# The opening of a Perceiver block in float32: order of the query weights, the last key's products, the value weights and the output bias

## The chip, the cores and the metric

One Trainium2 chip, one core. The metric is the device time of one execution in microseconds (us), the median of the runs shown. A profiled execution of the same kernel gives a trace in which time runs from the first instruction of the span.

TensorE (PE) does the matrix products and the transposes, VectorE (DVE) and ScalarE (ACT) the elementwise work, GpSimd (POOL) some of it too, and SyncE (SP) issues most of the DMAs. The engines run on their own queues, each in the order of its program, and meet at semaphores.

## The reference, cut to what matters

`x` is 32 batches of 32 tokens of 512; the context is 32 batches of 257 rows of 512. The block adds three parts to `x` one after the other: cross attention with 16 heads (keys and values from the context), a retention layer, and a feed-forward layer on quantised weights. Only the first part and its start bear on the change:

```python
x = x + xattn(layernorm(x), ctx, ctx, mask, W_q, b_q, W_k, b_k, W_v, b_v, W_o, b_o)
x = x + attn(layernorm(x), ...)
x = x + ffn(layernorm(x), ...)

def xattn(q, k, v, mask, W_q, b_q, W_k, b_k, W_v, b_v, W_o, b_o):
    Q, K, V = heads(q @ W_q + b_q), heads(k @ W_k + b_k), heads(v @ W_v + b_v)
    p = softmax(where(mask == 0, -1e9, Q @ K.T / sqrt(32)))
    return merge(p @ V) @ W_o + b_o
```

## The kernel before

All arrays are float32. A float32 product is made of three products of rounded parts: each operand is split into a high part (the rounded copy, made by ACT) and a low part (what is left, made by DVE or POOL), and `product` (lines 228 to 234) issues for each of the four chunks of 128 inputs high times high, high times low and low times high, so twelve matmuls for one output of 128 by 512.

**The opening** runs up to the attention. The 1024 tokens are eight tiles of 128 (`X`, T = 8). For each tile DVE takes mean and variance (`measure_x`, two tiles at a time as their DMA lands), POOL takes the reciprocal deviation (`invert_deviation`), DVE normalises (`scale_x`, into one of the two buffers of `xn`), PE transposes (`turn_x`, into bank 0 or 1), ACT writes the high part of the transposed tile (`x_high`) and DVE the low part (`x_low`). Four tiles make one half of `xT`. The queries are eight products on PE, four output groups for each half (`project_queries`, n = 0 to 7); ACT adds the bias and keeps each (`keep_queries`, into `qT`).

Weights come in through the two buffers of `stage`: the value weights (`w_xv`, number 1) in `stage[1]`, the query weights (`w_xq`, number 0) in `stage[0]`, then the key weights (`w_xk`, number 2) in `stage[0]` again. `split_weight(n)` makes the two parts of number n, on ACT the high and on DVE the low one. The query weights are split in halves by input chunk: chunks 2 and 3 by ACT (line 771) and POOL (line 1028), chunks 0 and 1 by ACT (line 773) and DVE (line 1206).

The value of the context's last key (number 256 of 0 to 256) is made for all 32 batches at once, in plain float32 from `stage[1]` (`project_last`, four matmuls of 32 by 512 into bank 3, line 383). ACT copies it out (`vlast`), SP stores it, and each batch reads its part back (`load_last`).

PE's order in the opening is: transposes 0 and 1, last key 0, transpose 2, last key 1, transpose 3, last keys 2 and 3, then queries 0, transposes 4 and 5, queries 1, transposes 6 and 7, queries 2 to 7. A wait for all of the query weights' low parts stands before queries 0.

SP's queue in the opening: tokens 0 to 3 (two DMAs), value weights, query weights; when the query weights have landed, tokens 4 to 7; then the key weights and the first batch's context. The small inputs (`small`: three biases of 2 KB, the output bias spread over 128 partitions, 256 KB, and the mask four times, 32.1 KB each) are issued by ACT's queue, behind the identity matrix and the last key's inputs.

**The attention** runs over 32 batches (`sequence`): keys, values, scores on PE, the mask and row maximum on DVE, the exponentials on ACT, and the mixing of batch b - 1 between the products of batch b. DVE splits the context of batch b + 1 (`split_context`) within batch b, into one of two buffers; PE waits for that ahead of the keys. POOL picks the queries of each batch out of `qT` (`pick_queries`) and, beside that, loads and quantises the weights of the feed-forward layer (`load_chunk`, `pass_chunk`, `quantise_chunk`); ACT sums the magnitudes of a chunk in `sum_magnitudes`.

**The output bias** `b_xo` is added to all of `X` by one POOL instruction (line 1034, 128 by 4096). It stands in the opening, behind the last `scale_x`; DVE waits for it (`residual_biased`, line 1230) after the opening and before its first `sequence`, so ahead of `split_context(1, 1)`, since the bias row lies where the attention writes.

## Time and profile before

| what | value |
|---|---|
| median of 3 runs | 737.05 us (736.45 to 737.53) |
| the profiled execution | 737.45 us |
| its span, first to last instruction | 735.6 us |
| PE busy | 708.3 us, 96% of the span |
| DVE, ACT, POOL busy | 400.3, 323.1 and 222.3 us |
| first query product on PE | 20.20 us |
| first key product on PE (opening over) | 44.65 us |

In the rows further down, a row of the timeline gives start, duration, engine, line, operation, output and inputs with their shapes, and how many instructions are merged in it; the bracket at the end is the engine's idle time just before and what ended it. A row of the chain gives start, share of time in us, and what ran or was waited for.

### The profile page before, as it was taken

What the parts mean: (1) busy time and instruction counts of PE and PEld (TensorE: products, weight loads), DVE (VectorE), ACT (ScalarE), POOL (GpSimd) and SP (SyncE); (2) the same over time, 40 slices, a digit from 0 to 9 for tenths busy, and PEclk for the clock granted to TensorE, in tenths of its full rate; (3) what the DMA queues carried; (4) which work ended last, traced back from release to release, by engine and by line L of the source; (5) the groups of instructions that cost most, each with busy time, mean ns of one, the idle gap of its engine ahead of it and who ended that gap; (6) DMA issues with size and microseconds to landing.
All of it is one profiled execution on the core that took longest, in us unless ns stands there. A gap on an engine that the chain in (4) does not pass through costs nothing.

```text
span 735.6 us, 18479 instructions
## 1 busy us (share of the span) xinstructions
PE 708.3 (96%) x7349; PEld 574.0 (78%) x7364; DVE 400.3 (54%) x1081; ACT 323.1 (44%) x695; POOL 222.3 (30%) x176
## 2 busy tenths in 40 slices
PE   4999999999999999999999999999998999999987
PEld 1788888888888888888988988877776667766743
DVE  4843333333575255255253333357567888897786
ACT  3525556555444444443443543555325324433434
POOL 2610001000896655655550000001223342233120
PEclk9999999999999999999999999999999999999999
DMA  7241433433123222222112112435101022102201
GB/s 246 105 175 39 144 103 109 146 99 112 32 92 117 92 75 69 99 69 68 49 33 64 32 32 65 159 130 193 52 1 29 8 51 50 26 24 51 44 1 44
DMA packets 49353, 57.48 MB, mean 78 GB/s; under 512 B 17809, under 2 KB 38545, under 8 KB 48049
## 3 DMA queue, kind: packets, MB, share of 16 engines
q1 hardware_dynamic: 44560, 39.85, 17.7%
q0 software_dynamic: 3328, 16.78, 6.5%
q10 hardware_dynamic: 1440, 0.53, 0.3%
q8 instruction: 15, 0.25, 0.1%
q14 instruction: 10, 0.07, 0.0%
HBM read 51.19 MB, written 2.16 MB: 73 GB/s over the span
## 4 chain that ended last, share of the span: by engine, by line
PE 88%; DVE 5%; DMA 2%; issue 2%; ACT 1%; SPq 0%; POOL 0%; DVEq 0%; ACTq 0%
PE bank L232 68%; PE bank L447 4%; PE bank L608 3%; PE bank L461 3%; PE bank L438 3%; PE bank L647 2%; DMA stage<-in_w_xq 2%; PE bank L568 1%; PE bank L555 1%; PE bank L543 1%; DMA stage<-in_w_xo 1%; DVE s_sb L1416 1%; DVE h_max L1423 1%; DVE h_sb L1400 1%; PE bank L469 0%
## 5 line engine op out<-in xcount | busy, mean ns | idle before, releaser
L232 PE MATMUL bank<-ctx_high,wk_high 128*128 128x258 f32 x512 | 147.4, 288 | 0.2 <-ACT kT L798 0.2
L232 PE MATMUL bank<-ctx_low,wk_high 128*128 128x258 f32 x512 | 144.6, 282 | 0.0
L232 PE MATMUL bank<-ctx_high,wk_low 128*128 128x258 f32 x512 | 144.1, 282 | 0.0
L232 PEld LDWEIGHTS bank<-ctx_high,wk_high 128*128 128x128 f32 x512 | 96.8, 189 | 13.9 <-issue 13.4
L232 PE MATMUL bank<-wv_high,ctx_high 128*128 128x512 f32 x256 | 105.9, 414 | 0.0
L808 ACT ACTIVATE vals<-bank 128x512 f32<-128x512 f32 x64 | 38.2, 598 | 144.2 <-PE bank L232 144.2
L232 PE MATMUL bank<-wv_low,ctx_high 128*128 128x512 f32 x256 | 101.2, 395 | 0.0
L232 PE MATMUL bank<-wv_high,ctx_low 128*128 128x512 f32 x256 | 100.9, 394 | 0.0
L232 PEld LDWEIGHTS bank<-ctx_low,wk_high 128*128 128x128 f32 x512 | 96.7, 189 | 0.0
L232 PEld LDWEIGHTS bank<-ctx_high,wk_low 128*128 128x128 f32 x512 | 96.4, 188 | 0.0
L798 ACT ACTIVATE kT<-bank,bxk 128x257 f32<-128x257 f32 x128 | 60.2, 472 | 57.0 <-PE bank L232 56.8
L803 ACT ACTIVATE probs<-probs,nmax 128x257 f32<-128x257 f32 x128 | 64.0, 503 | 34.4 <-DVE nmax L1237 34.4
L1257 DVE TENSOR_TENSOR o_sb<-last_part,bank 128x128 f32<-128x128 f32 x32 | 9.2, 288 | 122.6 <-PE bank L461 122.5
L1042 POOL COPY qs<-qT 128x128 f32<-128x128 f32 (+1 forms) x32 | 10.0, 314 | 160.3 <-PE bank L438 150.9
L1082 POOL TENSOR_SCALAR stage<-stage 128x2048 f32<-128x2048 f32 x8 | 57.1, 7141 | 0.7
L232 PEld LDWEIGHTS bank<-wv_high,ctx_low 128*128 128x128 f32 x256 | 48.1, 188 | 11.3
L232 PEld LDWEIGHTS bank<-wv_low,ctx_high 128*128 128x128 f32 x256 | 48.3, 188 | 8.5
L232 PEld LDWEIGHTS bank<-wv_high,ctx_high 128*128 128x128 f32 x256 | 48.2, 188 | 8.5
L1237 DVE CUSTOM_DVE_ANT_0 probs<-bank,mbias 128x257 f32<-128x257 f32 x128 | 47.6, 422 | 7.9 <-issue 7.9
L1267 DVE TENSOR_TENSOR OT<-bank,bxv 128x128 f32 (+1 forms) x32 | 9.3, 292 | 77.6 <-PE bank L469 77.5
L1190 DVE CAST ctx_high<-raw 128x1032 fp32r<-128x1032 f32 x32 | 45.9, 1434 | 1.8 <-DMA raw<-in_ctx_t 1.8
L1053 POOL DMA_DIRECT2D stage<-in_w x16 | 13.1, 820 | 106.8 <-ACT stage L834 104.9
(218 smaller groups left out, 1397.8 us busy)
## 6 DMA issues: line engine op xcount, KB each, us to landing
raw<-in_ctx_t SPq DMA_DIRECT2D x32, 514.0 KB, 4.0
stage<-in_w POOLq DMA_DIRECT2D x16, 1024.0 KB, 5.9
X<-in_x SPq DMA_DIRECT2D x4, 512.0 KB, 4.2
v_last<-last_values SPq DMA_DIRECT2D x32, 64.0 KB
out<-X SPq DMA_DIRECT2D x8, 256.0 KB, 2.3
stage<-in_w_xv SPq DMA_DIRECT2D x1, 1024.0 KB, 10.3
stage<-in_w_xq SPq DMA_DIRECT2D x1, 1024.0 KB, 12.6
stage<-in_w_xk SPq DMA_DIRECT2D x1, 1024.0 KB, 5.7
```

The source lines that it names most:

```text
L232: last = pe.matmul(to, left(i, c), right(j, c), start=(c == 0 and i + j == 0), stop=(c == C - 1 and i == 1))
L438: last = pe.matmul(bank[4 + g][S * place:S * (place + 1), 0:KEYS], qs[par][rows, g, :], kT[rows, g, :], start=True, stop=True)
L447: last = pe.transpose(bank[4 + half][:, g * P:(g + 1) * P], probs[:, g, half * P:(half + 1) * P], idf[:, :])
L461: last = pe.matmul(bank[3][DH * j:DH * (j + 1), g * DH:(g + 1) * DH], pT[:, half, g, j * S:(j + 1) * S], vals[:, par, half, h * DH:(h + 1) ...
L608: last = pe.matmul(bank[UP_BANK[n]][:, :], yqT[:, c, :], w1q[:, c, n * 512:(n + 1) * 512], start=(c == 0), stop=(c == C - 1))
L647: last = pe.matmul(bank[to][:, :], hqT[:, f, :], w2q[:, f, :], start=(f == 0), stop=(f == FC - 1))
L798: act.activation(kT[:, m, :], bank[m % 3][:, 0:KEYS], ACT.Identity, bias=bxk[:, m:m + 1]).then_inc(keys_kept, 1)
L803: act.activation(probs[:, g, :], probs[:, g, :], ACT.Exp, bias=nmax[:, g:g + 1], scale=-1.0, accum_out=rowsum[:, g:g + 1]).then_inc(exps_r ...
L808: act.activation(vals[:, par, half, :], bank[1 + half][:, :], ACT.Copy).then_inc(values_kept, 1)
L1082: pool.tensor_scalar(at, at, ROUND, 1.0, ALU.subtract, ALU.min).then_inc(ffn_step, 1)
L1190: dve.tensor_copy(high[:, :, :], raw[:, :, :]).then_inc(context_high, 1)
L1237: dve.tensor_tensor_reduce(out=probs[:, g, :], in0=bank[4 + g][:, 0:KEYS], in1=mbias[:, :], scale=-SCALE, scalar=BIG, op0=ALU.add, op1=ALU ...
```

## The change

- ACT no longer issues the small inputs; SP does, right behind the query weights and ahead of tokens 4 to 7.
- The query weights are split by columns: four parts of 128 output columns over all four input chunks, ACT the high and DVE the low part of each. Queries n of the first half wait for part n only. POOL takes no part.
- The transposes use three banks in turn instead of two. PE does transposes 0 to 3, queries 0 and 1, the last key's four matmuls, transposes 4 and 5, queries 2, transposes 6 and 7, queries 3 to 7.
- The value weights are split right behind the query weights, on ACT and on DVE, and so ahead of the mask, `measure_x(2)` and `measure_x(3)` on DVE.
- DVE measures tokens 2 and 3 ahead of `scale_x(0)`.
- POOL adds the output bias behind the first two `pick_queries`, and so behind all eight query groups. DVE's wait for it stays where it was.

```diff
--- before.py
+++ after.py
@@ -166,7 +166,7 @@
             [sem(f"x{k}_landed") for k in range(T // 2)], sem("ident_landed"), sem("small_landed"))
         stage_landed = [sem("stage0_landed"), sem("stage1_landed")]
         weights_high, weights_low = sem("weights_high"), sem("weights_low")
-        lastT_landed, wxq_rest_high, wxq_rest_low = sem("lastT_landed"), sem("wxq_rest_high"), sem("wxq_rest_low")
+        lastT_landed, wxq_high, wxq_low = sem("lastT_landed"), sem("wxq_high"), sem("wxq_low")
         placed_landed = {"v": sem("v_landed"), "g": sem("g_landed")}
         placed_high, placed_low, b1_landed = sem("placed_high"), sem("placed_low"), sem("b1_landed")
         inputs_set, exponents_set, residual_biased = sem("inputs_set"), sem("exponents_set"), sem("residual_biased")
@@ -270,8 +270,6 @@
             def load_weight(n):
                 if n >= 2:
                     sp.wait_ge(weights_low, n - 1)
-                    if n == 2:
-                        sp.wait_ge(wxq_rest_low, 1)
                     if n == 3:
                         sp.wait_ge(last_projected, 1)
                 sp.dma_start(stage[n % 2][:, :, :], chunked(staged_weights[n][0])).then_inc(stage_landed[n % 2], 16)
@@ -285,6 +283,8 @@
             load_tokens(1)
             load_weight(1)
             load_weight(0)
+            for dst, src in small:
+                sp.dma_start(dst, src).then_inc(small_landed, 16)
             staged_ready(sp, 0)
             load_tokens(2)
             load_tokens(3)
@@ -364,16 +364,18 @@
 
             def turn_x(t):
                 pe.wait_ge(x_scaled, t + 1)
-                if t >= 2:
-                    pe.wait_ge(xT_low, t - 1)
+                if t >= 3:
+                    pe.wait_ge(xT_low, t - 2)
                 for c in range(C):
-                    last = pe.transpose(bank[t % 2][:, c * P:(c + 1) * P], xn[:, t % 2, c * P:(c + 1) * P], idf[:, :])
+                    last = pe.transpose(bank[t % 3][:, c * P:(c + 1) * P], xn[:, t % 2, c * P:(c + 1) * P], idf[:, :])
                 last.then_inc(x_turned, 1)
 
             def project_queries(n):
                 half, g = n // C, n % C
                 if g == 0:
                     pe.wait_ge(xT_low, (half + 1) * C)
+                if half == 0:
+                    pe.wait_ge(*((wxq_low, g + 1) if g < C - 1 else (weights_low, 1)))
                 if n >= C:
                     pe.wait_ge(q_kept, n - C + 1)
                 product(pe, bank[4 + n % 4][:, :], lambda i, c: wxq[i][:, c, g * P:(g + 1) * P],
@@ -387,21 +389,19 @@
             pe.wait_ge(ident_landed, 16)
             turn_x(0)
             turn_x(1)
+            turn_x(2)
+            turn_x(3)
+            project_queries(0)
+            project_queries(1)
             pe.wait_ge(lastT_landed, 16)
             staged_ready(pe, 1)
-            project_last(0)
-            turn_x(2)
-            project_last(1)
-            turn_x(3)
-            project_last(2)
-            project_last(3)
-            pe.wait_ge(weights_low, 1)
-            pe.wait_ge(wxq_rest_low, 1)
-            for k in range(2):
-                project_queries(k)
-                turn_x(4 + 2 * k)
-                turn_x(5 + 2 * k)
+            for c in range(C):
+                project_last(c)
+            turn_x(4)
+            turn_x(5)
             project_queries(2)
+            turn_x(6)
+            turn_x(7)
             project_queries(3)
             project_queries(4)
             project_queries(5)
@@ -747,8 +747,6 @@
         def _(act):
             act.dma_start(idf[:, :], ident).then_inc(ident_landed, 16)
             act.dma_start(lastT[:, :, :], last_t.rearrange("c p b -> p c b")).then_inc(lastT_landed, 16)
-            for dst, src in small:
-                act.dma_start(dst, src).then_inc(small_landed, 16)
 
             def split_weight(n):
                 staged_ready(act, n)
@@ -756,7 +754,7 @@
 
             def x_high(t):
                 act.wait_ge(x_turned, t + 1)
-                act.activation(xT[t // C][0][:, :, t % C * P:(t % C + 1) * P], bank[t % 2][:, :].rearrange("p (c n) -> p c n", c=C),
+                act.activation(xT[t // C][0][:, :, t % C * P:(t % C + 1) * P], bank[t % 3][:, :].rearrange("p (c n) -> p c n", c=C),
                                ACT.Copy).then_inc(xT_high, 1)
 
             def keep_queries(n):
@@ -765,13 +763,19 @@
                 act.activation(qT[half][:, g, :], bank[4 + n % 4][:, :], ACT.Identity,
                                bias=bxq[:, g:g + 1]).then_inc(q_kept, 1)
 
-            x_high(0)
-            x_high(1)
+            for t in range(C):
+                x_high(t)
             staged_ready(act, 0)
-            act.activation(wxq[0][:, 2:4, :], stage[0][:, 2:4, :], ACT.Copy).then_inc(wxq_rest_high, 1)
-            x_high(2)
-            act.activation(wxq[0][:, 0:2, :], stage[0][:, 0:2, :], ACT.Copy).then_inc(weights_high, 1)
-            x_high(3)
+            for g in range(C):
+                part = slice(g * P, (g + 1) * P)
+                act.activation(wxq[0][:, :, part], stage[0][:, :, part], ACT.Copy).then_inc(
+                    wxq_high if g < C - 1 else weights_high, 1)
+            split_weight(1)
+            act.wait_ge(small_landed, 16 * len(small))
+            keep_queries(0)
+            keep_queries(1)
+            x_high(4)
+            x_high(5)
             act.wait_ge(last_projected, 1)
             for g in range(C):
                 to = vlast[0:B, :].rearrange("b (j g w) -> b g j w", j=HG, g=C)[:, g, :, :]
@@ -779,13 +783,9 @@
                 act.activation(to[:, g:HG, :], of[:, 0:HG - g, :], ACT.Copy).then_inc(last_kept, 1)
                 if g:
                     act.activation(to[:, 0:g, :], of[:, HG - g:HG, :], ACT.Copy).then_inc(last_kept, 1)
-            act.wait_ge(small_landed, 16 * len(small))
-            for k in range(2):
-                keep_queries(k)
-                x_high(4 + 2 * k)
-                x_high(5 + 2 * k)
-            split_weight(1)
             keep_queries(2)
+            x_high(6)
+            x_high(7)
             keep_queries(3)
             split_weight(2)
             keep_queries(4)
@@ -1023,16 +1023,8 @@
                 pool.tensor_tensor(rs[:, 0:n], ve[:, 0:n], minus_half[:, 0:n], ALU.pow).then_inc(rstd, 1)
 
             for k in range(T // 2):
-                if k == 2:
-                    pool.wait_ge(wxq_rest_high, 1)
-                    pool.tensor_tensor(wxq[1][:, 2:4, :], stage[0][:, 2:4, :], wxq[0][:, 2:4, :].bitcast(F32),
-                                       ALU.subtract).then_inc(wxq_rest_low, 1)
                 part = [v[:, 2 * k:2 * k + 2] for v in x_norm]
                 invert_deviation(part, eps_ln, 2, 2 * k + 2, x_moments, x_veps, x_rstd, k)
-            pool.wait_ge(small_landed, 16 * len(small))
-            pool.wait_ge(x_scaled, T)
-            pool.tensor_tensor(X[:, :, :], X[:, :, :], row_xo[:, :].unsqueeze(1).broadcast_to([P, T, D]),
-                               ALU.add).then_inc(residual_biased, 1)
             pool.wait_ge(q_kept, 2 * C)
 
             def pick_queries(b, par, half):
@@ -1089,6 +1081,10 @@
 
             pick_queries(0, 0, 0)
             pick_queries(1, 1, 0)
+            pool.wait_ge(small_landed, 16 * len(small))
+            pool.wait_ge(x_scaled, T)
+            pool.tensor_tensor(X[:, :, :], X[:, :, :], row_xo[:, :].unsqueeze(1).broadcast_to([P, T, D]),
+                               ALU.add).then_inc(residual_biased, 1)
             pool.wait_ge(weights_low, 3)
             pool.wait_ge(last_projected, 1)
             load_chunk(0)
@@ -1179,7 +1175,7 @@
             def x_low(t):
                 dve.wait_ge(xT_high, t + 1)
                 high, low = [part[:, :, t % C * P:(t % C + 1) * P] for part in xT[t // C]]
-                dve.tensor_tensor(low, bank[t % 2][:, :].rearrange("p (c n) -> p c n", c=C),
+                dve.tensor_tensor(low, bank[t % 3][:, :].rearrange("p (c n) -> p c n", c=C),
                                   high.bitcast(F32), ALU.subtract).then_inc(xT_low, 1)
 
             def split_context(b, par):
@@ -1194,18 +1190,20 @@
 
             dve.memset(raw[:, :, KEYS:KPAD], 0.0).then_inc(inputs_set, 1)
             measure_x(0)
+            measure_x(1)
             scale_x(0)
-            measure_x(1)
             scale_x(1)
+            scale_x(2)
             x_low(0)
-            scale_x(2)
-            x_low(1)
             scale_x(3)
-            x_low(2)
-            dve.wait_ge(weights_high, 1)
-            dve.tensor_tensor(wxq[1][:, 0:2, :], stage[0][:, 0:2, :], wxq[0][:, 0:2, :].bitcast(F32),
-                              ALU.subtract).then_inc(weights_low, 1)
-            x_low(3)
+            for t in range(1, C):
+                x_low(t)
+            for g in range(C):
+                part = slice(g * P, (g + 1) * P)
+                dve.wait_ge(*((wxq_high, g + 1) if g < C - 1 else (weights_high, 1)))
+                dve.tensor_tensor(wxq[1][:, :, part], stage[0][:, :, part], wxq[0][:, :, part].bitcast(F32),
+                                  ALU.subtract).then_inc(wxq_low if g < C - 1 else weights_low, 1)
+            split_weight(1)
             dve.wait_ge(small_landed, 16 * len(small))
             dve.wait_ge(ident_landed, 16)
             dve.tensor_scalar(mbias_early[:, :], mask_i[:, :], 0, MASKED, ALU.is_equal, ALU.mult).then_inc(inputs_set, 1)
@@ -1220,7 +1218,6 @@
             scale_x(7)
             x_low(6)
             x_low(7)
-            split_weight(1)
             split_weight(2)
             dve.wait_ge(q_projected, C)
             split_context(0, 0)
```

## Rows read from the trace of the kernel before

**Rows 1.** The page, chain that ended last: shares of the span by engine
```profile
PE 88%; DVE 5%; DMA 2%; issue 2%; ACT 1%; SPq 0%; POOL 0%; DVEq 0%; ACTq 0%
```

**Rows 2.** Chain in order of time, from 0 to 80 us: start, share, what
```profile
2.31 12.55 DMA stage<-in_w_xq
...
14.88 1.06 ACT wxq_high L771
...
19.38 0.68 DVE xT_low L1182
...
70.47 5.96 PE bank L232 x48
```

**Rows 3.** Timeline of PE in the opening; L370 transposes, L383 last key, L232 queries
```profile
8.33 1.09 PE L370 MATMUL bank<-idf,xn 128*128 128x128 f32 x4 [8.33 <-DVE xn L1176]
...
12.17 1.89 PE L383 MATMUL bank<-stage,lastT 128*32 128x512 f32 x2 [0.95 <-DMA stage<-in_w_xv]
...
15.03 1.92 PE L383 MATMUL bank<-stage,lastT 128*32 128x512 f32 x2
...
17.55 1.90 PE L383 MATMUL bank<-stage,lastT 128*32 128x512 f32 x4
20.20 0.47 PE L232 MATMUL bank<-xT_high,wxq_high 128*128 128x512 f32 x1 [0.75 <-DVE xT_low L1182]
...
23.72 1.11 PE L370 MATMUL bank<-idf,xn 128*128 128x128 f32 x8 [0.54 <-DVE xn L1176]
```

**Rows 4.** Timelines of DVE and ACT, the first token tile
```profile
4.96 1.29 DVE L1166 BATCH_NORM_STATS2 x_stats<-X 128x6 f32<-128x512 f32 x2 [4.08 <-DMA X<-in_x]
6.16 0.30 DVE L1169 BATCH_NORM_AGGREGATE x_moments<-x_stats 128x2 f32<-128x6 f32 x2
7.64 0.55 DVE L1176 TENSOR_SCALAR xn<-X,x_moments,x_rstd 128x512 f32<-128x512 f32 x1 [1.18 <-POOL x_rstd L1023]
...
9.46 0.60 ACT L759 ACTIVATE xT_high<-bank 128x512 fp32r<-128x512 f32 x1 [2.04 <-PE bank L370]
...
10.09 0.69 DVE L1182 TENSOR_TENSOR xT_low<-bank,xT_high 128x512 fp32r<-128x512 f32 x1
```

**Rows 5.** Busy by stretch; the last three columns: granted clock, DMA share, GB/s
```profile
12.00:13.50 1.50, 1.33 (x2) 0.18 (x2) 1.03 (x2) 0.00 (x0) 0.00 (x0) 1.00 0.71 249
2.00:13.00 11.00, 3.04 (x10) 1.61 (x10) 6.26 (x14) 2.48 (x3) 2.03 (x4) 1.00 0.97 323
```

**Rows 6.** DMA issues: tile, queue, count, KB each, us from issue to landing
```profile
stage<-in_w_xq SPq DMA_DIRECT2D x1, 1024.0 KB, 12.6
...
row_xo<-in_b_xo ACTq DMA_DIRECT2D x1, 256.0 KB, 7.2
...
mask_i<-in_mask ACTq DMA_DIRECT2D x4, 32.1 KB, 7.2
```

**Rows 7.** Timelines of POOL and DVE: the output bias and the weights' low parts
```profile
27.39 9.05 POOL L1034 TENSOR_TENSOR X<-X,row_xo 128x4096 f32<-128x4096 f32 x1 [2.71 <-DVE xn L1176]
...
31.12 7.47 DVE L1159 TENSOR_TENSOR wv_low<-stage,wv_high 128x2048 fp32r<-128x2048 f32 x1 [1.01 <-ACT wv_high L755]
...
38.52 2.28 DVE L1159 TENSOR_TENSOR wk_low<-stage,wk_high 128x2048 fp32r<-128x2048 f32 x1
```

**Rows 8.** Timelines of PE, ACT, POOL and DVE from the opening into the attention
```profile
44.65 0.28 PE L232 MATMUL bank<-ctx_high,wk_high 128*128 128x258 f32 x1
44.85 0.69 ACT L765 ACTIVATE qT<-bank,bxq 128x512 f32<-128x512 f32 x1 [2.03 <-PE bank L232]
...
45.60 0.53 POOL L1042 COPY qs<-qT 128x128 f32<-128x128 f32 x2 [9.16 <-ACT qT L765]
...
46.91 0.70 DVE L1190 CAST ctx_high<-raw 128x1032 fp32r<-128x1032 f32 x1 [1.76 <-DMA raw<-in_ctx_t]
47.64 1.24 DVE L1192 TENSOR_TENSOR ctx_low<-raw,ctx_high 128x1032 fp32r<-128x1032 f32 x1
...
56.68 0.39 PE L232 MATMUL bank<-ctx_high,wk_high 128*128 128x258 f32 x1
...
69.66 1.91 ACT L834 ACTIVATE stage<-stage 128x2048 f32<-128x2048 f32 x1
```

## The prediction

> **What bounds the kernel now.** I read the page's chain first: it is PE for 88% of the span [rows 1], so a change in the opening is worth only what it moves the first key product, which stands at 44.65 us [rows 8], and what it costs PE afterwards. The chain in order of time says what holds the opening: the query weights' DMA until 14.88, then their split, then the low part of token tile 3, which stands behind that split on DVE and ends at 20.06 [rows 2]. The timeline of PE shows queries 0 starting at 20.20 right behind that [rows 3]. From there on PE has one more gap, 0.54 us ahead of transposes 4 and 5 [rows 3]. So PE's opening is two pieces: the start at 20.20, and 24.45 us of work and that gap up to 44.65. The same rows show that the last key's matmuls and transposes 0 to 3 lie before 20.20, in time in which PE would have waited anyway. The change starts the queries earlier, but puts the last key's matmuls behind them.
>
> **The earlier start of the queries.** Two things must be there: the four token tiles and the first column part of the weights.
>
> Tiles. The first pair's moments end at 6.16 + 0.30 = 6.46; POOL's reciprocal lets DVE scale at 7.64 [rows 4]. In that gap the second pair's statistics (1.5 us by the first pair's 4.96 to 6.46) now run, so tile 0 is scaled at about 8.05, 0.4 later, and PE's transposes start 0.69 after that as before (7.64 to 8.33), at 8.75. With three banks the four transposes can follow each other: 4 x 1.09 [rows 3] gives 13.15. ACT's high part adds 0.04 + 0.60, DVE's low part 0.03 + 0.69 [rows 4]: tile 3 is whole at 14.5.
>
> Weights. They landed at 14.88, 12.6 us after issue [rows 6]. The small inputs that shared the transfers until then now come behind: 256 KB + 4 x 32.1 KB [rows 6] and three biases, 0.39 MB. At the 323 GB/s that all queues moved from 2 to 13 us [rows 5] that is 1.2 us, so 13.7. A part has 512 elements per partition: on ACT about 0.60, as a tile's high part of that size [rows 4]; on DVE 0.65, from 1.24 for 1032 [rows 8] and 2.28 for 2048 elements [rows 7]. ACT is free of tile 3 at 13.8 and ready with part 0 at 14.4; DVE follows tile 3 and is done at 15.2. Queries 0 start at 15.25, 4.95 earlier. Parts 1 to 3 take 0.65 each and a product lasts 24.45/8, under 3 us, so none is waited for. Bounds: if the weights land no earlier, 14.88 + 0.60 + 0.65 and handovers give 16.2, 0.95 later; if they land earlier still, tile 3 holds the start at about 15.2.
>
> **What comes back onto PE.** The last key's four matmuls: the second two took 1.90 [rows 3], so 3.8 us, now between queries 1 and transposes 4. The gap of 0.54 goes: PE comes to transpose 4 at 15.25 + 2 x 2.7 + 3.8 = 24.45, while DVE, after the value weights' low part (2.28 without POOL beside it [rows 7]) at about 20.2, the mask and two pairs of statistics at 1.5 each, has scaled tile 4 at about 24.2. The cover is under 0.3 us; each us that DVE is later costs a us less this, unless PE is late itself. (A product is 2.7: 24.45 less 0.54 and two pairs of transposes at 1.11 [rows 3], over 8.) Together: 4.95 - 3.8 + 0.54 = 1.7 us gained.
>
> **TensorE's clock.** The granted clock is printed as 1.00 for all stretches [rows 5], but the durations show both levels: two records of the last key took 1.89 and 1.92 us at 12.17 and 15.03, four took 1.90 at 17.55, and four transposes 1.09 at 8.33 against 1.11 for eight at 23.72 [rows 3]. So PE ran at 1.2 GHz until about 17.0 and at 2.4 GHz from there, before any query. The slow work was in waiting time. After the change the queries start at 15.25 with only transposes before them, unbroken from 8.75 to 13.15, and 2.1 us of waiting. Bound from below: those transposes bring the rise, no loss. From above: the rise came 4.8 us after PE's unbroken work began (12.17 to 17.0); counted from 15.25 that is 4.8 us at half speed, 2.4 us lost. I take 1.9: of those 4.8 us plain matmuls were 1.89 + 1.92 = 3.8, and the transposes at 8.33 had not brought a rise, so the nearest row is that of the matmuls; 3.8 us at half speed lose 1.9.
>
> The trace cannot tell whether transposes count. The Trainium skill ("TensorE: Matmul & The Clock Gate", Part 4: PE-mode transpose) says that in transpose mode the engine does not count as busy in the way that raises the clock; by that the sum has the 1.9 or more and not 0. That transposes do run at double speed once the clock is up, this trace shows.
>
> **The output bias on POOL.** It takes 9.05 us [rows 7]. In the opening it cost PE nothing: DVE's value weights took 7.47 beside it against 2.28 for the key weights alone, but even so the key weights were ready at 40.80 [rows 7], 3.85 ahead of 44.65. That this delay goes is worth nothing, then. In its new place it starts when POOL has picked two batches: the last queries are kept at 45.54, the picks run 45.60 to 46.13 [rows 8], so it ends at 46.15 + 9.05 = 55.2 by the old times. DVE waits for it, and queued behind that wait is the split of context 1, which took 0.70 + 1.24, 46.91 to 48.88 [rows 8]. Now it runs 55.25 to 57.2. PE waits for it ahead of the keys of batch 1, which started at 56.68 [rows 8]: a new stall of 0.6 us, whatever the opening's length, since both ends move with the last query. Bounds 0.4 to 0.9. Next on DVE, the mask of batch 0 is late by as much as PE is. The context of batch 2 is issued when that split is done, 8 us later than before; PE wants it split at 70.47 [rows 2], so with 13 us left for a load and a 1.94 us split I cost it at nothing. POOL's first two chunk loads come 9 us later, at about 55; ACT sums the first at 69.66 [rows 8], also nothing. If that cover were gone, each us would hold ACT and with it the values.
>
> **Moves at no cost.** ACT loses eight DMA issues ahead of its table load, but its first work waits for PE until 9.46 [rows 4]. SP gains them while it would wait for the query weights. Tokens 4 to 7 are issued as those land and come behind 0.39 MB, 1.2 us; DVE wants them at 20.8. The small inputs land near 15, wanted at 18 by ACT's first bias. The last key's copies move from 19.5 to about 26; SP's load behind them waits for the split of context 0 anyway.
>
> **Sum.** -1.7 + 1.9 + 0.6 = +0.8 us. On the profiled 737.45 (span 735.6 and 1.85 around it) that is 738.25; that execution lies 0.40 over the median of 737.05, so the forecast is 737.8, its own range 737.0 to 738.6.
>
> **The rivals.** One: the clock is up when the queries start. For it: the transposes become 4.4 us of unbroken work, almost the 4.8 after which it rose. Against it: the waiting of 2.1 us behind them, and that the transposes from 8.33 on had brought nothing. Then -1.7 + 0 + 0.6 = -1.1, 735.95; with the stall at its lower bound and the start a little earlier, up to -1.6. Two, the slower side: the query weights' last packets are not held by the small inputs. For it: from 12 to 13.5 the DMA share had already fallen to 0.71 [rows 5], yet the landing came at 14.88. Then the start moves by 0.95 and the sum is +1.75, 738.8; with the clock's upper bound +2.25, 739.3. It decides from a landing at about 14.6 on, 0.9 after the forecast's 13.7: there the start is 0.7 later and the sum passes +1.5. Three: the new stall does not show, because POOL's addition gets through faster without DVE beside it; then each case is 0.6 lower. Against it: DVE's value weights end 2.1 us after POOL's addition [rows 7], so DVE seems to have waited for POOL and not POOL for DVE.
>
> **How the numbers follow.** A measurement of this kernel tells about 0.2%, 1.5 us, from no change. Forecast 0.45, the clock up 0.33, the late landing 0.22. Faster by over 0.2% are near half of the second case and a little of the third rival: 0.19. Slower by over 0.2%: two thirds of the late landing and an eighth of the forecast: 0.20. Within: 0.61. Signs are mixed, so the range goes from rival one with its bounds, 735.6, to rival two, 739.2.
>
> **What would show it.** Queries 0 at 15.2 to 15.3 on PE (16.2 by rival two, with the weights' landing at 14.6 or later). The twelve matmuls of queries 0 at about 0.45 us from start to start, twice the 2.7/12 of the rest: the clock's loss is half the time that this lasts; by rival one they run at 0.23 from the first on. The last key's four at 3.8 us without a gap behind them. POOL's addition for 9 us right behind the picks, DVE idle during it, and PE with a gap near 0.6 ahead of the keys of batch 1, released by DVE's low part of the context. The forecast is wrong if PE waits for tile 4 behind the last key, if the first key product moves by more than 2 us either way, or if the context of batch 2 holds PE at all.

## The result, and the profile after

| | before | after |
|---|---|---|
| median, 8 runs each | 736.76 us | 738.86 us (737.18 to 739.18) |
| after over before | | 1.0019, 95% interval 1.001 to 1.0028 |
| profiled execution, its span | 737.45, 735.6 us | 739.0, 737.2 us |
| queries 0 start on PE | 20.20 | 14.94 |
| first key product, batch 0 | 44.65 | 45.18 |
| first key product, batch 1 | 56.68 | 57.77 |

The change makes the kernel slower by 0.19%, some 1.4 us by the ratio; the two medians lie 2.10 apart (the forecast was 0.8, in a range of 735.6 to 739.2). The queries start 5.26 us earlier and the opening still ends 0.53 later. The timeline of PE in the opening after the change (columns as in the rows of before; L370 transposes, L232 queries, L385 last key):

```profile
8.76 4.07 PE L370 MATMUL bank<-idf,xn 128*128 128x128 f32 x16 [8.76 <-DVE xn L1172]
14.94 0.77 PE L232 MATMUL bank<-xT_high,wxq_high 128*128 128x512 f32 x1 [2.10 <-DVE wxq_low L1204]
...
15.50 0.63 PE L232 MATMUL bank<-xT_low,wxq_high 128*128 128x512 f32 x1
15.93 0.63 PE L232 MATMUL bank<-xT_high,wxq_low 128*128 128x512 f32 x1
...
21.05 0.43 PE L232 MATMUL bank<-xT_high,wxq_low 128*128 128x512 f32 x1
21.32 0.39 PE L232 MATMUL bank<-xT_high,wxq_high 128*128 128x512 f32 x1
21.55 0.39 PE L232 MATMUL bank<-xT_low,wxq_high 128*128 128x512 f32 x1
...
23.45 3.62 PE L385 MATMUL bank<-stage,lastT 128*32 128x512 f32 x8
27.00 1.09 PE L370 MATMUL bank<-idf,xn 128*128 128x128 f32 x8
```

What to see: the query matmuls start 0.43 us apart up to 21.05 and 0.23 apart from 21.32. So the clock stood at the lower of its two levels until about 21.1. Queries 0 and 1 take 8.51 us (14.94 to 23.45). Behind the last key there is no gap; transposes 4 and 5 follow at once, where PE idled 0.54 before [rows 3].

The timeline from the opening into the attention, all engines:

```profile
45.18 0.28 PE L232 MATMUL bank<-ctx_high,wk_high 128*128 128x258 f32 x1
...
46.63 9.03 POOL L1086 TENSOR_TENSOR X<-X,row_xo 128x4096 f32<-128x4096 f32 x1
...
55.74 0.70 DVE L1186 CAST ctx_high<-raw 128x1032 fp32r<-128x1032 f32 x1 [10.06 <-POOL X L1086]
56.48 1.23 DVE L1188 TENSOR_TENSOR ctx_low<-raw,ctx_high 128x1032 fp32r<-128x1032 f32 x1
...
57.77 0.39 PE L232 MATMUL bank<-ctx_high,wk_high 128*128 128x258 f32 x1 [0.48 <-DVE ctx_low L1188]
```

DVE idles for 10 us until POOL is through, splits context 1, and PE waits for that. Batch 1's keys follow batch 0's by 12.59 us, against 12.03 before [rows 8].

So 1.09 us were lost by 57.77. The end of the span is 1.55 later. Most of the rest appears at one step of the tail, where SP issues the turn of a quantised tile (`yq`, written by DVE). Before, then after:

```profile
647.07 1.37 DVE L1393 TENSOR_SCALAR yq<-y_sb 128x512 bf16<-128x512 f32 x1
648.51 1.20 SPq L349 DMA_TRANSPOSE yqT<-yq  x1
```
```profile
648.28 1.37 DVE L1390 TENSOR_SCALAR yq<-y_sb 128x512 bf16<-128x512 f32 x1
650.15 1.19 SPq L349 DMA_TRANSPOSE yqT<-yq  x1
```

SP issued 0.07 us after DVE's end (648.44) before the change and 0.50 after it (649.65) now: 0.43 us that the prediction had no term for.

### The profile page after: what moved, and what is told of

Its sections match the earlier page's. It is cut to its first block, busy times and chain, and to the rows that moved or that the text cites. A ratio compares the mean times of both kernels' runs of the same rounds, so it can differ in the third digit from the quotient of the medians.

```text
span 737.2 us, 18481 instructions
## 1 busy us (share of the span) xinstructions
PE 709.6 (96%) x7349; PEld 576.5 (78%) x7364; DVE 395.7 (54%) x1084; ACT 323.1 (44%) x697; POOL 220.1 (30%) x175
## 3 DMA queue, kind: packets, MB, share of 16 engines
HBM read 51.19 MB, written 2.16 MB: 72 GB/s over the span
## 4 chain that ended last, share of the span: by engine, by line
PE 83%; DVE 6%; issue 5%; DMA 2%; ACT 2%; POOL 2%; SPq 0%; DVEq 0%; ACTq 0%; POOLq 0%
PE bank L232 63%; PE bank L447 4%; PE bank L608 3%; PE bank L461 3%; PE bank L438 3%; PE bank L647 2%; POOL X L1086 1%; PE bank L568 1%; DMA stage<-in_w_xo 1%; PE bank L555 1%; DMA X<-in_x 1%; PE bank L543 1%; DVE s_sb L1413 1%; DVE h_max L1420 1%; DVE h_sb L1397 1%
## 5 line engine op out<-in xcount | busy, mean ns | idle before, releaser
L232 PE MATMUL bank<-ctx_high,wk_high 128*128 128x258 f32 x512 | 147.4, 288 | 0.7 <-DVE ctx_low L1188 0.5
L232 PE MATMUL bank<-ctx_low,wk_high 128*128 128x258 f32 x512 | 144.6, 282 | 0.0
L232 PE MATMUL bank<-ctx_high,wk_low 128*128 128x258 f32 x512 | 144.1, 281 | 0.0
L232 PEld LDWEIGHTS bank<-ctx_high,wk_high 128*128 128x128 f32 x512 | 96.8, 189 | 14.3 <-issue 12.9
L232 PE MATMUL bank<-wv_high,ctx_high 128*128 128x512 f32 x256 | 105.9, 414 | 0.0
L232 PE MATMUL bank<-wv_low,ctx_high 128*128 128x512 f32 x256 | 101.2, 395 | 0.0
L232 PE MATMUL bank<-wv_high,ctx_low 128*128 128x512 f32 x256 | 100.9, 394 | 0.0
L232 PEld LDWEIGHTS bank<-ctx_low,wk_high 128*128 128x128 f32 x512 | 96.7, 189 | 0.0
L232 PEld LDWEIGHTS bank<-ctx_high,wk_low 128*128 128x128 f32 x512 | 96.4, 188 | 0.0
L232 PEld LDWEIGHTS bank<-wv_high,ctx_low 128*128 128x128 f32 x256 | 48.1, 188 | 11.3
L232 PEld LDWEIGHTS bank<-wv_high,ctx_high 128*128 128x128 f32 x256 | 48.2, 188 | 8.6
L232 PEld LDWEIGHTS bank<-wv_low,ctx_high 128*128 128x128 f32 x256 | 48.3, 189 | 8.4
```

The source lines that it names most:

```text
L232: last = pe.matmul(to, left(i, c), right(j, c), start=(c == 0 and i + j == 0), stop=(c == C - 1 and i == 1))
```

## The experiments

Ratios are against the kernel before, run on the same chip; the changed kernel itself is at 1.0019. Line numbers are each kernel's own.

**last_ahead: the last key ahead of the queries again**

```diff
             turn_x(3)
+            pe.wait_ge(lastT_landed, 16)
+            staged_ready(pe, 1)
+            for c in range(C):
+                project_last(c)
             project_queries(0)
             project_queries(1)
-            pe.wait_ge(lastT_landed, 16)
-            staged_ready(pe, 1)
-            for c in range(C):
-                project_last(c)
```

> The changed kernel with one part undone: the last key's four matmuls stand ahead of queries 0 again. Theory (the clock): in the changed kernel queries 0 and most of queries 1 ran at the low clock, 14.94 to 21.1, because only transposes stood before them. Here the last key takes the slow stretch, from 12.9 on, at 1.9 us each until the clock is up, so queries 0 start at about 19 and run at 2.7 us a group from the first; the first key product comes at about 43.5, 1.7 earlier than the 45.18 of the changed kernel, and the total falls by as much. Rival (the order alone, the clock has no part): the last key takes 3.6 us, queries 0 start at about 16.6, and as the same work stands on PE in either order the first key product stays at 45.2.

Measured: ratio 0.9983 (0.9974 to 0.9992), median 735.57. Timeline of PE:

```profile
8.74 4.07 PE L370 MATMUL bank<-idf,xn 128*128 128x128 f32 x16 [8.74 <-DVE xn L1172]
12.73 4.69 PE L385 MATMUL bank<-stage,lastT 128*32 128x512 f32 x8
17.36 0.50 PE L232 MATMUL bank<-xT_high,wxq_high 128*128 128x512 f32 x1
...
41.51 0.28 PE L232 MATMUL bank<-ctx_high,wk_high 128*128 128x258 f32 x1
```

The last key takes 4.69 us, not the 6.1 that the theory left for it (12.9 to 19), since the clock came up within it; queries 0 start at 17.36 and run at full speed, and the first key product comes 3.67 earlier than in the changed kernel, twice the 1.7 expected. Theory and rival had both left out that the last key now fills the 2.10 us in which PE waited ahead of the queries. That is 2.1 of the 3.67. The rest is the clock: queries 0 and 1 take about 2.8 less, the last key 1.0 more, and 0.2 go to a gap in front of transpose 4. So this run does not part the order from the clock by itself; the next two do. This one edit turns the loss into a gain.

**warm_matmul and warm_transpose: PE kept busy ahead of the queries**

```diff
             pe.wait_ge(ident_landed, 16)
+            def warm(n):
+                for _ in range(n):
+                    pe.matmul(bank[7][:, 0:P], idf[:, :], idf[:, :], start=True, stop=True)
+            warm(10)
             turn_x(0)
             turn_x(1)
+            warm(2)
             turn_x(2)
+            warm(2)
             turn_x(3)
+            warm(8)
```

warm_transpose has `pe.transpose(bank[7][:, 0:P], idf[:, :], idf[:, :])` instead, 16, 4, 4 and 14 of them.

> The changed kernel with plain float32 matmuls of the identity added on PE, ten ahead of the first transpose and two, two and eight between and behind the transposes, into a bank that is written over later; the result does not depend on them. Theory (the clock): the clock is up before queries 0, whose twelve matmuls then start 0.23 us apart; two groups take 5.4 instead of 8.5 us, the first key product comes at about 42.3, 2.9 earlier than in the changed kernel, and the total falls by 2.9. Rival (the slow first groups have another cause, such as the splits running beside them): queries 0 still take 5 us and the first key product stays at 45.2 or comes later by what the added matmuls delay.

> As warm_matmul, but the added work are transposes of the identity in about the same time: sixteen ahead of the first real transpose, then four, four and fourteen. Theory (transposes do not bring the clock up): queries 0 are as slow as in the changed kernel, 5 us, first key product at 45.2 or a little later. Rival (transposes count as any work): as warm_matmul, first key product at about 42.3 and total lower by 2.9.

Measured: 0.9979 (0.9969 to 0.9989) and 0.9989 (0.9979 to 0.9999). Timelines of PE, plain matmuls and then transposes:

```profile
14.78 0.47 PE L232 MATMUL bank<-xT_high,wxq_high 128*128 128x512 f32 x1 [0.66 <-DVE wxq_low L1212]
...
20.43 3.62 PE L385 MATMUL bank<-stage,lastT 128*32 128x512 f32 x8
...
42.17 0.28 PE L232 MATMUL bank<-ctx_high,wk_high 128*128 128x258 f32 x1
```
```profile
3.73 3.67 PE L392 MATMUL bank<-idf 128*128 128x128 f32 x16 [3.73 <-DMA idf<-in_ident]
8.70 1.11 PE L370 MATMUL bank<-idf,xn 128*128 128x128 f32 x8 [1.29 <-DVE xn L1180]
...
14.71 0.47 PE L232 MATMUL bank<-xT_high,wxq_high 128*128 128x512 f32 x1 [1.18 <-DVE wxq_low L1212]
...
20.36 3.62 PE L385 MATMUL bank<-stage,lastT 128*32 128x512 f32 x8
...
42.10 0.28 PE L232 MATMUL bank<-ctx_high,wk_high 128*128 128x258 f32 x1
```

Queries 0 and 1 take 5.65 us in both, so the low clock cost the changed kernel's profiled execution 8.51 - 5.65 = 2.86 us; 45.18 - 42.17 is 3.01. Transposes did it as well as matmuls did: in warm_transpose nothing but transposes had run when the first eight of the tokens took 1.11 us at 8.70, where four took 1.09 before [rows 3]. Its theory falls and its rival holds: transposes do bring the clock up.

**bias_opening: the output bias in the opening again**

```diff
                 invert_deviation(part, eps_ln, 2, 2 * k + 2, x_moments, x_veps, x_rstd, k)
+            pool.wait_ge(small_landed, 16 * len(small))
+            pool.wait_ge(x_scaled, T)
+            pool.tensor_tensor(X[:, :, :], X[:, :, :], row_xo[:, :].unsqueeze(1).broadcast_to([P, T, D]),
+                               ALU.add).then_inc(residual_biased, 1)
...
             pick_queries(1, 1, 0)
-            pool.wait_ge(small_landed, 16 * len(small))
...
```

> The changed kernel with one part undone: POOL adds the output bias in the opening again. Theory: the keys of batch 1 follow those of batch 0 by 12.03 us as in the kernel before, not by 12.59, and the total falls by 0.55. DVE's key weights start beside POOL's addition and end some 3 us later, at about 42, still ahead of the first key product at 45.18, which doesn't move. Rival: DVE's split of the key weights and of context 0 end later than 45.2 and hold the first key product, so the gain is given back in the opening: total unchanged or up to 1 us slower.

Measured: 1.001 (1.0 to 1.002), 0.09% under the changed kernel's 1.0019; the two intervals overlap, so the stage has to carry the verdict. POOL, DVE and PE:

```profile
29.01 9.04 POOL L1030 TENSOR_TENSOR X<-X,row_xo 128x4096 f32<-128x4096 f32 x1 [5.13 <-DVE xn L1172]
35.38 4.83 DVE L1155 TENSOR_TENSOR wk_low<-stage,wk_high 128x2048 fp32r<-128x2048 f32 x1 [3.63 <-ACT wk_high L753]
...
43.53 0.28 PE L232 MATMUL bank<-ctx_high,wk_high 128*128 128x258 f32 x1
...
55.57 0.39 PE L232 MATMUL bank<-ctx_high,wk_high 128*128 128x258 f32 x1
```

DVE's key weights end 2.16 us after POOL does (40.21 against 38.05), early enough for 43.53, and batch 1's keys follow at 12.04: the stall is gone. The first key product came at 43.53 and not at 45.18: 0.41 of these 1.65 us is the queries' earlier start (14.53), the rest the clock. This execution shows it by the busy time of each stretch (the third column from the right is the granted clock) and on PE, up to 24 us:

```profile
13.00:15.00 2.00, 0.47 (x2) 0.46 (x3) 2.00 (x5) 2.00 (x5) 0.00 (x0) 1.00 0.66 180
15.10:18.50 3.40, 3.40 (x10) 2.63 (x9) 2.62 (x3) 1.84 (x2) 0.00 (x0) 0.50 0.74 251
18.50:21.00 2.50, 2.50 (x12) 2.05 (x11) 2.50 (x8) 0.69 (x1) 0.00 (x0) 0.99 0.99 358
```
```profile
8.82 3.61 PE L370 MATMUL bank<-idf,xn 128*128 128x128 f32 x16 [8.82 <-DVE xn L1172]
14.53 0.47 PE L232 MATMUL bank<-xT_high,wxq_high 128*128 128x512 f32 x1 [2.10 <-DVE wxq_low L1204]
...
21.79 2.76 PE L385 MATMUL bank<-stage,lastT 128*32 128x512 f32 x6
```

The sixteen transposes took 3.61 here against 4.07: the clock came up before they were done. Then PE waited 2.1 us for the query weights, and the clock fell at about 15.1, within queries 0. Queries 0 and 1 took 7.26 us (to 21.79), 1.6 over the 5.65. In the changed kernel's own profile it went otherwise: its transposes took 4.07 us, all at the slow pace, no fall is on record, and the first rise came at about 21.1.

**small_act: the small inputs issued by ACT again**

```diff
             load_weight(0)
-            for dst, src in small:
-                sp.dma_start(dst, src).then_inc(small_landed, 16)
...
             act.dma_start(lastT[:, :, :], last_t.rearrange("c p b -> p c b")).then_inc(lastT_landed, 16)
+            for dst, src in small:
+                act.dma_start(dst, src).then_inc(small_landed, 16)
```

> The changed kernel with one part undone: ACT issues the small inputs again, so they share the transfers with the weights. Two things are asked. First, the weights: by the prediction's step they land 1.2 us later than with the small inputs behind them (13.4 in the changed kernel), at 14.6 to 14.9, and queries 0 start about 1 us later, at 15.9; by the rival (the last packets come late for another reason) they land at 13.4 all the same. Second, the tail: the changed kernel and all its variants so far show 0.4 us more than the kernel before between 600 and 653 us, at one turn of a quantised tile that SP issues. Theory: SP's program is eight issues longer and an instruction load of its own falls there; then it is gone here. Rival: it has nothing to do with SP's program; then it stays.

Measured: 1.0023 (1.0012 to 1.0033). SP issues tokens 4 to 7 when the query weights have landed, so its row dates the landing; changed kernel, then small_act, with small_act's queries and tail:

```profile
13.09 0.93 SPq L280 DMA_DIRECT2D X<-in_x  x2
```
```profile
14.15 0.90 SPq L280 DMA_DIRECT2D X<-in_x  x2
...
15.65 0.77 PE L232 MATMUL bank<-xT_high,wxq_high 128*128 128x512 f32 x1 [3.10 <-DVE wxq_low L1204]
...
647.65 1.37 DVE L1390 TENSOR_SCALAR yq<-y_sb 128x512 bf16<-128x512 f32 x1
649.10 1.20 SPq L347 DMA_TRANSPOSE yqT<-yq  x1
```

The weights land 1.06 us later (than 13.09; the expectation had 13.4) and queries 0 start 0.71 later, so most of the step holds and the second rival falls. Before the change they landed at 14.87, though; where the other 0.72 us of the earlier landing come from stays open. In the tail SP issues 0.08 after DVE's end (649.02), as before the change. All nine profiled kernels with the eight issues on SP show 0.49 or 0.50 there, and the three without them (before, before_warm, small_act) 0.07 or 0.08. The 0.43 us therefore come with the eight issues in SP's program. An instruction load lies in that stretch in the changed kernel and none in small_act; that this load makes the delay was not tried by itself.

**before_warm: matmuls ahead of the transposes in the kernel before**

```diff
+            warm(10)
             turn_x(0)
             turn_x(1)
```

> The kernel before with ten plain matmuls of the identity ahead of the first transpose. Theory: the slow clock cost that kernel nothing, since the queries waited for their weights' parts anyway; the first key product stays at 44.65 within 0.3 and the total is unchanged. Rival: a faster last key would have let the queries start earlier, up to 1.5 us. As SP's program is that of the kernel before, the tail has no added 0.4 us at 648 us.

Measured: 1.0003 (0.9993 to 1.0013), first key product at 44.27. PE in the opening:

```profile
10.31 0.66 PE L370 MATMUL bank<-idf,xn 128*128 128x128 f32 x4 [1.20 <-DVE xn L1181]
...
13.59 1.12 PE L370 MATMUL bank<-idf,xn 128*128 128x128 f32 x4
```

The added matmuls took away only part of the slow stretch: the clock was up for the first transposes and down again for the third tile's (granted 0.51 from 11.3 to 14.5). With that part gone the first key product came 0.38 earlier and the total did not fall. What the rest of the slow stretch cost the kernel before was not measured; no run shows a price. With the change the work whose speed counts stands in that stretch.

**late_wait and late_wait_warm: DVE waits for the output bias only where it must**

```diff
-            dve.wait_ge(residual_biased, 1)
...
             sequence(0, 0, 0)
             sequence(1, 1, 0)
+            dve.wait_ge(residual_biased, 1)
             with dve.Fori(1, B // 2 - 1) as i:
```

on top of last_ahead; late_wait_warm with the ten, two and two matmuls of warm_matmul besides.

> The last key's matmuls ahead of the queries (as last_ahead), and DVE waits for POOL's output bias only ahead of the loop over batches 2 to 29, where the attention first writes over the bias row, so the split of context 1 no longer stands behind that wait. Theory: the stall is the wait's and not POOL's: the keys of batch 1 follow those of batch 0 by 12.03 us instead of 12.58, though POOL adds the bias at the same place, and the total is 0.5 lower than last_ahead, about 735.0. Rival: DVE's split beside POOL's addition is held by it (as DVE's value weights were in the kernel before), so the split still ends when POOL does and the distance stays at 12.58 or more.

> As late_wait, with plain matmuls of the identity ahead of the first transpose and two between the later ones. Theory: the clock is up before the last key's matmuls, which then take 3.6 us from about 12.3 on; queries 0 start at 16.1, the first key product comes at 40.3 and the total is 1.2 lower than late_wait's. Rival: the queries then wait for something else (the weights' low parts at 14.8 are there, so it could only be the key weights, which are split behind queries 3 and end at about 33): total as late_wait's.

Measured: 0.9966 (0.9954 to 0.9978) and 0.9969 (0.9956 to 0.9981). DVE, POOL and PE of late_wait:

```profile
22.98 1.11 PE L370 MATMUL bank<-idf,xn 128*128 128x128 f32 x8 [1.27 <-DVE xn L1172]
...
41.73 0.70 DVE L1186 CAST ctx_high<-raw 128x1032 fp32r<-128x1032 f32 x1
42.47 1.24 DVE L1188 TENSOR_TENSOR ctx_low<-raw,ctx_high 128x1032 fp32r<-128x1032 f32 x1
43.82 9.06 POOL L1086 TENSOR_TENSOR X<-X,row_xo 128x4096 f32<-128x4096 f32 x1
...
53.22 0.39 PE L232 MATMUL bank<-ctx_high,wk_high 128*128 128x258 f32 x1
```

The split now runs at 41.73, ahead of POOL's addition, and batch 1's keys follow batch 0's (41.18) by 12.04. The stall was the wait's place and not POOL's work. The split is over (43.71) when POOL begins, so the rival's case, the two side by side, did not arise. By the ratios the total is 1.3 us under last_ahead's, more than the 0.5 expected; the two were run on different chips, and where the rest comes from was not followed up. The warm version gains nothing over it: its rival holds in part, PE waits, but for something else than named there. In front of transpose 4 PE stands 1.27 us in late_wait and 2.10 in late_wait_warm, for DVE's scaling of tile 4; the latter's row:

```profile
23.25 1.11 PE L370 MATMUL bank<-idf,xn 128*128 128x128 f32 x8 [2.10 <-DVE xn L1179]
```

Behind this wait the clock did not fall: it reads 1.00 from 13 to 60 us.

**late_values and late_values_warm: the value weights split behind tile 7 again on DVE**

```diff
-            split_weight(1)
             dve.wait_ge(small_landed, 16 * len(small))
...
             x_low(7)
+            split_weight(1)
             split_weight(2)
```

on top of late_wait and late_wait_warm.

> As late_wait, and DVE makes the low part of the value weights behind token tile 7 again, as in the kernel before, instead of ahead of the statistics of tiles 4 to 7. Theory: in late_wait PE stood 1.27 us in front of transpose 4, released by DVE's scaling of tile 4, which the value weights' 2.29 us put off; here that gap is gone, the first key product comes about 1.3 earlier than the 41.18 of late_wait (from a like start of the queries), and the total is 1.0 to 1.3 lower. Rival: the value and key weights' low parts, now behind tile 7, end later than the queries and hold the first key or value product: total as late_wait's or slower.

> As late_wait_warm, with the same move of the value weights on DVE. In late_wait_warm PE stood 2.1 us in front of transpose 4. Theory: that gap goes, the first key product comes at about 39.3 and the total is 2 lower than late_wait_warm's, about 733. Rival: the added matmuls bring nothing that the last key's place ahead of the queries does not already bring, and the total is that of late_values.

Measured: 0.995 (0.9936 to 0.9964), median 733.16, and 0.9939 (0.9925 to 0.9953), median 732.76; these two are not told apart. PE of late_values:

```profile
12.54 3.62 PE L385 MATMUL bank<-stage,lastT 128*32 128x512 f32 x8
...
21.69 1.03 PE L370 MATMUL bank<-idf,xn 128*128 128x128 f32 x8
...
39.83 0.28 PE L232 MATMUL bank<-ctx_high,wk_high 128*128 128x258 f32 x1
```

No idling in front of transposes 4 and 5, and the first key product comes 1.35 earlier than in late_wait. So the early split of the value weights had a cost that the changed kernel hid, because its PE came to transpose 4 late itself (27.00). What remains of the change (the column parts, the small inputs on SP, the third bank, the earlier statistics, and the bias behind the picks with its wait two batches later) is worth 0.5%, with the last key in front. These two are the fastest versions found; they beat both kernels.

## Why the prediction was right

| step | forecast | profiled execution |
|---|---|---|
| queries 0 start earlier | 4.95 | 5.26 |
| last key's matmuls on PE's path | 3.8 | 3.55 |
| gap ahead of transposes 4 and 5 | gone, 0.54 | gone |
| the clock | 1.9 lost (0 to 2.4) | 2.86 lost |
| so the first key product | 0.2 later | 0.53 later |
| stall ahead of batch 1's keys | 0.6 | 0.56 |
| tail | 0 | 0.43 |
| total | +0.8 | +1.55 |

- The path was right: the opening gives its gain back through the last key and the clock, and the bias adds a stall by DVE's wait. The bias price was worked out from one POOL row and one split, and came to within 0.05. The clock's part was shown by the work added ahead of the queries (warm_matmul, warm_transpose), the place of the last key by last_ahead, the stall by bias_opening and once more by moving the wait alone (late_wait).
- The number was helped by luck. The measured median, 738.86, lies above the forecast's own range (737.0 to 738.6); the wide range holds it because rival two reached up to 739.2, and rival two's cause, a landing from 14.6 on, did not come: the weights landed at 13.1. By the ratio (1.0019 times 737.05, so 738.5) it lies just inside the forecast's own range.
- The start came 0.31 earlier than worked out. The weights landed at 13.1 and not at 13.7, so tile 3 set it, as the bound said: DVE ended tile 3's low part at 14.19 (forecast 14.5) with the first column part right behind.
- The clock is the term that was mis-sized, and the upper bound of 2.4 was too low. It was counted as a fixed stretch of work from queries 0 on; three profiled executions with this order of PE lost 2.86 (after), 1.6 (bias_opening) and 1.5 (small_act, queries 0 and 1 from 15.65 to 22.83). So it is not one number: 1.9 lies among them and the profiled execution of the changed kernel was at the high end. That 1.9 lies there is partly luck, as the next point says.
- The reason given for 1.9, that transposes may not count, fell. They raise the clock (warm_transpose; the 3.61 us in bias_opening). The loss came in two ways: in bias_opening and small_act the clock rose within the transposes and fell again about the end of the wait ahead of the queries (2.10 and 3.10 us; it fell at about 15.1 and 15.5), and in the profile of the changed kernel it did not rise before about 21.1. What decides between the two, for the same opening on PE, the runs do not show. The Trainium skill's sentence ("TensorE: Matmul & The Clock Gate", Part 4: PE-mode transpose) that transposes do not count does not hold for this kernel's float32 transposes.
- Rival one, no loss, did not come with the change; it came with added work ahead of the queries, which also cut PE's wait there to 0.66 and 1.18 us (warm_matmul, warm_transpose). In last_ahead the last key took the slow clock upon itself. Rival two fell with small_act. Rival three fell too: in its new place POOL's addition took 9.03 us.
- The 0.3 us of cover at tile 4 was seen, and what it would cost was said; it was no gap in the changed kernel, nor with the clock's loss gone (warm_matmul, warm_transpose). It came out once the last key stood in the wait ahead of the queries and PE reached transpose 4 earlier: 0.20 us in last_ahead, 1.27 and 2.10 in late_wait and late_wait_warm.
- The tail was not forecast. The issues moved to SP were costed by what they delay in the opening, not by their place in SP's program 640 us later.
- Some slips in the working change nothing: 24.45/8 is 3.06 and not under 3, four transposes from 8.75 end at 13.11 and not 13.15, and a gain of 1.6 from 737.05 gives 735.45 where the range starts at 735.6; at the other end 739.3 became 739.2.

## What to carry to other kernels

Idle time of PE ahead of a bound stretch isn't free to give away: work that stands in it costs nothing and can take the slow clock upon itself, as the last key did, so an edit that moves such work behind the bound stretch can pay twice, with its own time and with the slow start of what takes its place. A wait is best put ahead of the first instruction that needs it; the nine microseconds on POOL were harmless and the wait standing two batches too early was not. Try the parts of a bundle one by one: here most of them together gave 0.5%, and two orderings (the last key's and the value weights') and one wait turned that into a loss.

## What the runs showed of the hardware that was not expected

- The granted clock fell after a wait of 2.1 us and stayed at 0.50 from 15.1 to 18.5 us with PE busy for all of it (bias_opening); behind a wait of the same 2.10 us in late_wait_warm it did not fall. The length of a wait alone thus does not tell. The clock column is no proof ahead of a kernel's first fall or rise: it printed 1.00 from 2 to 13.5 us in the kernel before, while the pace of the transposes was half [rows 3, 5].
- The same happens near the end, in four of the twelve profiled executions (warm_matmul, small_act, before_warm, late_wait); all twelve have the same wait of 1.51 us there. In late_wait the clock went to 0.50 behind it, and four products took 1.83 us and the last twelve 3.47; in late_values, after the same wait, 1.02 and 2.75. From the first transpose behind the wait to the end that is 6.79 against 5.10 us, so 1.7 us. It shows in the totals of one kernel: late_wait's executions with a mean granted clock of 0.998 took 735.81 to 736.51 us, those with 1.000 took 734.27 to 734.93.

```profile
725.30:728.60 3.30, 3.30 (x12) 1.43 (x11) 1.19 (x3) 0.61 (x2) 0.00 (x0) 0.50 0.00 0
```
```profile
723.91 1.25 PE L629 MATMUL bank<-idb,hq 128*128 128x128 bf16 x12 [1.51 <-DVE hq L1560]
725.18 1.83 PE L636 MATMUL bank<-w2q,hqT 128*128 128x512 bf16 x4
...
727.23 3.47 PE L636 MATMUL bank<-w2q,hqT 128*128 128x512 bf16 x12
```

- Eight DMA issues more in SP's program delayed one issue by 0.43 us some 640 us later (0.49 or 0.50 after DVE's end in all nine profiled kernels that have them, 0.07 or 0.08 in the three that have not).
